# Gated attention with its loops written out, the value product in halves, and three tiles of weighted scores

## The chip, the cores and the metric

The kernel runs on one core of a Trainium2 chip. Its time is the device time of one execution in microseconds (us); lower is better. The engines are TensorE (PE; the profile shows its weight loads apart, as PEld), VectorE (DVE), ScalarE (ACT), GpSimd (POOL) and SyncE (SP), which issues the transfers.

## What is computed

A network of four layers on an image batch of 2 x 48 x 48 tokens with 384 channels: a selective scan, a gated attention, a box similarity and an attention with relative positions, each behind a group norm and added to its input. The change touches the second layer only. For each of its 24 heads (2 images x 12 heads of 32 channels, 2304 tokens):

```
p = softmax(scale * q @ k.T)                 # per query
w = p * gate(query, key)                     # gate: a product of 120-row factors
w = w / (sum over queries + 1e-8)            # here: keys on the partitions
out = w.T @ v
```

The kernel needs two passes over the scores. The first has queries on the partitions and finds each query's maximum and sum of exponentials; they become a bias per query, split in three bf16 rows. The second has keys on the partitions; the bias enters as three more rows of the product.

## The kernel before

`gated_attention` works a head in 18 tiles (QT) of 128 rows, and each tile in five chunks of columns (NC), four of 464 and one of 448. PSUM has eight banks: two for scores of the first pass (SCORE_A), two for those of the second (SCORE_B), two for gates (GATE), and two for the head's output (O_BANK and the next).

Work of three heads is woven together by `steps`. In one step, while head `h` makes its first pass, head `two` ends its second pass (its last six tiles, AHEAD) and then head `one` begins its own (its first 12 tiles). `pair` works two tiles. The order in a step is: `sums` (DVE and ACT work on `one`), a pair, `logs` (two ACT table loads and five small DVE operations), a pair, `turn` (PE turns the bias), a pair, `flush` (the last weighing and value product of `two`, and the copy to `osb`), `attend`, an opening pair, and then an inner loop of five turns, a pair each. Heads 2 to 22 and thus three steps at a time are an outer loop of seven rounds; the steps 0, 1 and 23 and two last ones are written out.

For each chunk the engines do the following, with semaphores between them:

- PE: `keys` (second pass, two matmuls, L2203), `score` (first pass, two matmuls, L2195), `weights` of the chunk before (the gate, one matmul, L2212). All go through `product` (L2185). In a tile's last chunk comes `values` (L2217) of the tile before: for each of the two output banks (o) four matmuls of 128x32 by 128x288 in float32, one for each quarter of the output's partitions.
- DVE: the maximum of the score (L2356), a small step of `scale_values` in chunks 1 to 3 (L2341, L2345, L2348), and `weigh` of the chunk before (L2332), which multiplies gate and exponential into `w`.
- ACT: the exponential of the keys' score into `e` (L2284), then that of the first pass with its sum (L2287).

A score waits until the exponential of the score two chunks before has freed its bank; keys likewise. `w` has two slots, and the first weighing of a tile waits until the product of the tile two before is out (`s_output`). SP (L2121 to L2170) stores a head's output, writes and reads back the bias rows and loads the operands of the head three ahead.

Of the kernel before, what the change touches and what calls it, by code (L numbers as in the profile page):

```python
# [12 lines left out]
L = H * W  # L13
# [1986 lines left out]
def gated_attention(nc, nhb, dh, loads, score_sets, gate, v_dram, att_out, bias_dram, identb):  # L2000
# [21 lines left out]
    NA = len(SCORE_A)  # L2022
    EB = NC
    bias_rows = score_sets[0][2]
    with Phase(nc, "at1") as ph:
# [5 lines left out]
        w = ph.sb("w", [128, 2, L])  # L2031
        vs = ph.sb("vs", [128, 2, dh])
# [12 lines left out]
        dpart = ph.sb("dpart", [128, 2, NC])  # L2045
        djunk = ph.sb("djunk", [128, 2, NC])
        zero = ph.sb("zero", [128, 2])
        dsum = ph.sb("dsum", [128, 2])
        drec = ph.sb("drec", [128, 2])
# [12 lines left out]
        def bank(first, k, c):  # L2062

            return ps[:, first[(NC * k + c) % len(first)], 0:chunks[c][1]]
# [7 lines left out]
        def steps(eng, pair, sums=nothing, logs=nothing, turn=nothing, flush=nothing, begin=nothing,  # L2072
                  attend=nothing, end=nothing):

            def step(h, one, two):
                begin(h)
                if one:  # L2080
                    sums(one)
                if h or two:
                    pair(h, 0, two, QT - AHEAD, False)
                if one:
                    logs(one)
                if h or two:
                    pair(h, 2, two, QT - AHEAD + 2, False)
                if one:
                    turn(one, h)
                if h or two:  # L2090
                    pair(h, 4, two, QT - AHEAD + 4, False)
# [10 lines left out]
            def head(n, i=0):  # L2102
                return Head(n + 3 * i, n % 3, i + n // 3)

            step(head(0), None, None)
            step(head(1), head(0), None)
            rounds, left = (nhb - 2) // 3, (nhb - 2) % 3
            with eng.Fori(0, rounds) as i:
                for u in range(2, 5):
                    step(head(u, i), head(u - 1, i), head(u - 2, i))  # L2110
            for u in range(nhb - left, nhb):
                step(head(u), head(u - 1), head(u - 2))
            step(None, head(nhb - 1), head(nhb - 2))
            step(None, None, head(nhb - 1))

        with nc.Block() as block:
# [4 lines left out]
            def _(sp):  # L2121
# [42 lines left out]
                rounds = (nhb - 3) // 3  # L2164
                with sp.Fori(0, rounds) as i:
                    for u in range(3):
                        step(Head(3 * i + u + 1, (u + 1) % 3, None), Head(3 * i + u, u, None), True)
                for n in range(3 * rounds, nhb - 1):
                    step(Head(n + 1, (n + 1) % 3, None), Head(n, n % 3, None), n + 3 < nhb)
# [8 lines left out]
            def _(pe):  # L2178
                pe.sem_inc(s_output, 2)
# [15 lines left out]
                def score(h, t, k_, c):  # L2195


                    pe.wait_ge(s_exped, CHUNKS * h.n + NC * t + (c + 1))
                    for n, (q, k, rows) in enumerate(score_sets):
                        last = product(bank(SCORE_A, k_, c), q, k, rows, h.buf, t, c, n == 0, n == len(score_sets) - 1)  # L2200
                    last.then_inc(s_scored, 1)

                def keys(h, t, k_, c):  # L2203


                    pe.wait_ge(s_keys_exped, CHUNKS * h.n + NC * t + (c + 1))
                    for n, (q, k, rows) in enumerate(score_sets):
                        last = product(bank(SCORE_B, k_, c), k, q, rows + (3 if n == 0 else 0), h.buf, t, c, n == 0,
                                       n == len(score_sets) - 1)
                    last.then_inc(s_keys_scored, 1)  # L2210

                def weights(h, t, k, c):  # L2212

                    pe.wait_ge(s_weighted, CHUNKS * h.n + NC * t + (c + 5 - len(GATE)))
                    product(bank(GATE, k, c), gate[1], gate[0], gate[2], h.buf, t, c, True, True).then_inc(s_gate, 1)

                def values(h, t, k, o, start=False, stop=False):  # L2217
# [10 lines left out]
                def pair(a, ta, b, tb, opening):  # L2228
                    for k in range(2):
                        first = opening and k == 0  # L2230
                        for c in range(NC):
                            if b:
                                keys(b, tb + k, k, c)
                            if a:
                                score(a, ta + k, k, c)

                            if b and c:
                                weights(b, tb + k, k, c - 1)
                            elif b and not first:
                                weights(b, tb + (k - 1), 1 - k, NC - 1)  # L2240
                            if not b:
                                continue
                            if c == NC - 1 and not first:
                                if opening:

                                    pe.wait_ge(s_output_taken, b.n + 1)
                                for o in range(NO):
                                    values(b, tb + (k - 1), 1 - k, o, start=opening)
# [18 lines left out]
                steps(pe, pair, turn=turn, flush=flush, begin=begin, attend=attend)  # L2267

            @block.scalar
            def _(act):  # L2270
                act.sem_inc(s_exped, NA)
                act.sem_inc(s_keys_exped, 2)
# [3 lines left out]
                def pair(a, ta, b, tb, opening):  # L2276
                    for k in range(2):
                        for c in range(NC):
                            if b:
# [4 lines left out]
                                act.activation(e[:, (NC * k + c) % EB, 0:chunks[c][1]], bank(SCORE_B, k, c), ACT.Exp).then_inc(s_keys_exped, 1)  # L2284
                            if a:
                                act.wait_ge(s_max_taken, CHUNKS * a.n + NC * (ta + k) + (c + 1))
                                act.activation(junk[:, (NC * k + c) % NA, 0:chunks[c][1]], bank(SCORE_A, k, c), ACT.Exp,  # L2287
                                               bias=nmax[:, ta + k, c:c + 1],
# [19 lines left out]
                steps(act, pair, sums=sums, logs=logs, turn=turn)  # L2308

            @block.vector  # L2310
            def _(dve):
# [12 lines left out]
                def weigh(h, t, k, c):  # L2324
# [5 lines left out]
                    dve.wait_ge(s_keys_exped, n_b + 3)  # L2330
                    dve.wait_ge(s_gate, n_b + 1)
                    dve.scalar_tensor_tensor(w[:, k, part(c)], bank(GATE, k, c), 1.0,  # L2332
                                             e[:, (NC * k + c) % EB, 0:chunks[c][1]], ALU.mult, ALU.mult,
                                             accum_out=dpart[:, k, c:c + 1]).then_inc(s_weighted, 1)

                def scale_values(h, t, k, step):
# [14 lines left out]
                def pair(a, ta, b, tb, opening):  # L2351
                    for k in range(2):
                        for c in range(NC):
                            if a:
                                dve.wait_ge(s_scored, CHUNKS * a.n + NC * (ta + k) + (c + 1))
                                dve.tensor_reduce(nmax[:, ta + k, c:c + 1], bank(SCORE_A, k, c), AX.X, ALU.max,  # L2356
# [3 lines left out]
                            first = opening and k == 0  # L2360
                            if 0 < c <= 3 and not first:
                                scale_values(b, tb + (k - 1), 1 - k, c - 1)
                            if c:
                                weigh(b, tb + k, k, c - 1)
                            elif not first:
                                weigh(b, tb + (k - 1), 1 - k, NC - 1)
# [22 lines left out]
                def flush(two):  # L2389
                    weigh(two, QT - 1, 1, NC - 1)  # L2390
                    for step in range(3):
                        scale_values(two, QT - 1, 1, step)
                    dve.wait_ge(s_output, QT * two.n + (QT + 2))
# [4 lines left out]
                steps(dve, pair, sums=sums, logs=logs, flush=flush)  # L2398
# [570 lines left out]
```

## Time and profile before

| | us |
|---|---|
| median of 3 runs | 9721.48 (9720.16 to 9724.07) |
| profiled execution, its own time | 9713.73 |
| its span, first to last instruction | 9712.0 |
| stage of the gated attention in it | 3109 to 6268 |
| PE, DVE, ACT busy over the span | 7632.8, 6865.8, 4642.9 |
| mean granted clock of TensorE | 0.902 |

A row of the order of time shows the start, the duration, the engine, the line, the operation and what it writes and reads; in brackets stands how long the engine had been idle and what ended that. Matmuls are pipelined, so their durations overlap; their starts carry the argument. "issue" as a releaser is time in which the engine waited for nothing that the profile shows. Half of TensorE's full clock is 1.2 GHz, full is 2.4 GHz.

### The profile page before, as it was taken

How to read it: one execution, taken by the hardware profiler on the slowest of the kernel's cores; microseconds unless marked ns; L12 is line 12 of the kernel's file. 1: busy time of each engine (PE TensorE's matmuls, PEld its weight loads, DVE VectorE, ACT ScalarE, POOL GpSimd, SP SyncE). 2: the span in 40 equal slices, each digit the busy share in tenths (PEclk: the TensorE clock that was granted, in tenths of full speed). 3: DMA queues.
4: the chain of work that ended last, by engine and by line, in shares of the span. 5: the costliest groups of instructions: out<-in, count | busy, mean ns of one | idle time of the engine just before them, and what ended most of it. 6: DMA issues, size and time to landing. Idle time of an engine off the chain costs nothing. (4 is left out here: it accounts for less than half of the span.)

```text
span 9712.0 us, 148866 instructions
## 1 busy us (share of the span) xinstructions
PE 7632.8 (79%) x40308; PEld 3450.9 (36%) x40308; DVE 6865.8 (71%) x13906; ACT 4642.9 (48%) x9120; POOL 1695.9 (17%) x1484
## 2 busy tenths in 40 slices
PE   4956777776684899999999999834655699999994
PEld 2522333333342233333333333322344344444442
DVE  4868999995344688888888888659522466666662
ACT  0273333332123788888888888510247222222230
POOL 0005777773131000000000000031234000000000
PEclk9968999998795799999999999967765799999996
DMA  4146666663363011111111101131532443444425
GB/s 164 44 167 203 195 193 195 192 188 121 136 212 96 2 29 30 30 30 30 30 30 30 30 19 26 65 132 44 235 102 55 94 80 77 89 78 80 86 48 180
DMA packets 427100, 938.97 MB, mean 97 GB/s; under 512 B 140029, under 2 KB 263861, under 8 KB 397688
## 3 DMA queue, kind: packets, MB, share of 16 engines
q1 hardware_dynamic: 421400, 925.71, 33.2%
q10 hardware_dynamic: 5184, 7.08, 0.2%
q8 instruction: 238, 3.90, 0.2%
q14 instruction: 278, 2.28, 0.1%
HBM read 679.86 MB, written 252.72 MB: 96 GB/s over the span
## 5 line engine op out<-in xcount | busy, mean ns | idle before, releaser
L2356 DVE TENSOR_REDUCE at_nmax<-at_ps 128x464 f32 (+3 forms) x2160 | 1371.5, 635 | 404.5 <-PE at_ps L2185 394.7
L2287 ACT ACTIVATE at_junk<-at_ps,at_nmax 128x464 bf16<-128x464 f32 (+1 forms) x2160 | 1394.7, 646 | 395.9 <-DVE at_nmax L2356 362.7
L2332 DVE SCALAR_TENSOR_TENSOR at_w<-at_ps,at_e 128x464 f32<-128x464 f32 (+1 forms) x2160 | 1354.7, 628 | 29.2 <-PE at_ps L2185 23.3
L2284 ACT ACTIVATE at_e<-at_ps 128x464 f32<-128x464 f32 (+1 forms) x2160 | 1185.0, 549 | 142.0 <-PE at_ps L2185 121.5
L2714 ACT ACTIVATE at_w<-at_ps 128x768 f32<-128x768 f32 x648 | 525.6, 811 | 1341.7 <-PE at_ps L2643 1341.6
L799 POOL TENSOR_TENSOR ss_read<-ss_state,ss_cb 128x768 f32<-128x768 f32 x576 | 1043.2, 1811 | 145.9 <-DVE ss_state L926 109.5
L2751 DVE TENSOR_REDUCE at_nmax<-at_ps 128x1 f32<-128x384 f32 x1296 | 682.5, 554 | 398.1 <-PE at_ps L2617 339.9
L871 ACT ACTIVATE ss_ps<-ss_dt,ss_a_rate 128x768 f32<-128x768 f32 x576 | 521.3, 905 | 918.0 <-DVE ss_state L926 911.9
L2185 PE MATMUL at_ps<-at_ka,at_qa 96*128 96x464 bf16 (+1 forms) x2160 | 814.4, 377 | 168.0 <-ACT at_junk L2287 68.3
L834 PE MATMUL ss_ps<-ss_read,ss_idn 128*128 128x512 f32 (+1 forms) x2304 | 841.0, 490 | 34.3 <-POOL ss_read L799 34.3
L2185 PE MATMUL at_ps<-at_qa,at_ka 99*128 99x464 bf16 (+1 forms) x2160 | 783.9, 363 | 73.6 <-ACT at_e L2284 45.2
L2185 PE MATMUL at_ps<-at_kb,at_qb 96*128 96x464 bf16 (+1 forms) x2160 | 805.2, 373 | 0.0
L2185 PE MATMUL at_ps<-at_gi,at_gj 120*128 120x464 bf16 (+1 forms) x2160 | 782.4, 362 | 1.4 <-DVE at_w L2332 0.8
L2185 PE MATMUL at_ps<-at_qb,at_kb 96*128 96x464 bf16 (+1 forms) x2160 | 779.8, 361 | 0.0
L926 DVE TENSOR_TENSOR_SCAN ss_state<-ss_ps,ss_carry,ss_drive 128x768 f32<-128x768 f32 x384 | 691.6, 1801 | 0.0
L2788 DVE TENSOR_TENSOR at_acc<-at_acc,at_w 128x768 f32<-128x768 f32 x576 | 548.5, 952 | 166.3 <-ACT at_w L2714 159.0
L2643 PE MATMUL at_ps<-at_q,at_k 64*128 64x384 f32 x2592 | 594.1, 535 | 0.0
L1218 POOL MEMSET box_pad<- 128x4992 f32 x1 | 4.3, 4263 | 3340.2 <-POOLq L64 3340.2
L814 PE MATMUL ss_ps<-ss_pb,ss_sl 96*128 96x512 bf16 (+1 forms) x1152 | 286.7, 331 | 376.6 <-DVE ss_drive L910 331.4
L910 DVE TENSOR_TENSOR ss_drive<-ss_ps,ss_du 128x768 f32<-128x768 f32 x576 | 533.6, 926 | 7.0 <-issue 6.1
L2222 PE MATMUL at_ps<-at_w,at_vs 128*32 128x288 f32 x6912 | 509.5, 413 | 35.3 <-DVE at_vs L2348 35.3
L834 PEld LDWEIGHTS ss_ps<-ss_read,ss_idn 128*128 128x128 f32 x2304 | 394.3, 190 | 397.6 <-issue 277.9
(214 smaller groups left out, 11577.4 us busy)
## 6 DMA issues: line engine op xcount, KB each, us to landing
ss_cb<-c_rows SPq DMA_DIRECT2D x1152, 192.0 KB, 3.4
split<-ps_p SPq DMA_DIRECT2D x72, 576.0 KB, 6.1
gn_x<-x SPq DMA_DIRECT2D x12, 2304.0 KB, 18.9
plain<-ps_y SPq DMA_DIRECT2D x24, 1152.0 KB, 4.2
at_rel<-rel_h SPq DMA_DIRECT2D x108, 216.0 KB
xn<-gn_x SPq DMA_DIRECT2D x9, 2304.0 KB, 9.6
at_xs<-split SPq DMA_DIRECT2D x36, 576.0 KB
at_xs<-split SPq DMA_DIRECT2D x36, 432.0 KB
```

The costliest lines, as they stand in the source:

```text
L799: pool.tensor_tensor(read[:, r, :], state[:, r, :], cb[:, r, :], ALU.mult).then_inc(s_product, 1)
L834: last = pe.matmul(y_ps[:, at:at + w], idn[:, :], read[:, r, at:at + w], start=False, stop=stop, skip_group_check=True)
L910: dve.tensor_tensor(drive[:, r, :], b_ps, du[:, (KINDS * k + t) % 2, HL * h:HL * (h + 1)], ALU.mult).then_inc(s_drive, 1)
L926: dve.tensor_tensor_scan(state[:, r, :], decay[r % 2], drive[:, r, :], before, ALU.mult, ALU.add).then_inc(s_state, 1)
L2185: return pe.matmul(out, cols(ops[lhs][0:rows, buf, :], 128)[:, tile, :], ops[rhs][0:rows, buf, part(c)], start=start, stop=stop)
L2284: act.activation(e[:, (NC * k + c) % EB, 0:chunks[c][1]], bank(SCORE_B, k, c), ACT.Exp).then_inc(s_keys_exped, 1)
L2287: act.activation(junk[:, (NC * k + c) % NA, 0:chunks[c][1]], bank(SCORE_A, k, c), ACT.Exp, bias=nmax[:, ta + k, c:c + 1], accum_out=zsum[: ...
L2332: dve.scalar_tensor_tensor(w[:, k, part(c)], bank(GATE, k, c), 1.0, e[:, (NC * k + c) % EB, 0:chunks[c][1]], ALU.mult, ALU.mult, accum_out ...
L2356: dve.tensor_reduce(nmax[:, ta + k, c:c + 1], bank(SCORE_A, k, c), AX.X, ALU.max, negate=True).then_inc(s_max_taken, 1)
L2643: last = pe.matmul(bank(B_BANK + NSUB * (b % 2) + sub), tile(k32[rows, rk, :], m), q32[rows, r, :], start=False, stop=True, skip_group_che ...
L2751: dve.tensor_reduce(nmax[:, a // NKC, a % NKC:a % NKC + 1], bank(A_BANK + a % 2), AX.X, ALU.max, negate=True).then_inc(s_max_taken, 1)
L2788: dve.tensor_tensor(acc[:, u % 2, :], acc[:, u % 2, :], w[:, b % WB, :], ALU.add).then_inc(s_acc, 1)
```

## The change

- The inner loop, the outer loop and SP's loop are written out, so every wait has a constant. `pair(a, ta, b, tb, opening)` becomes `run(a, ta, b, tb, tiles, opening)` over any number of tiles, indexed by the true tile `t`.
- `values(h, t, o)` is called by halves: half 0 of tile t-1 behind the fifth chunk of tile t, half 1 of tile t-2 behind the second chunk of tile t. `flush` issues the half that is left over.
- `w`, `vs` and the small tiles beside them have three slots (WB) in place of two, and `s_output` starts at three.
- Banks, the order of all other work, and what is computed stay.

```
-        w = ph.sb("w", [128, 2, L])
-        vs = ph.sb("vs", [128, 2, dh])
+        w = ph.sb("w", [128, WB, L])
+        vs = ph.sb("vs", [128, WB, dh])
...
-                    pair(h, AHEAD, one, 0, True)
-                    with eng.Fori(1, (QT - AHEAD) // 2) as i:
-                        pair(h, AHEAD + 2 * i, one, 2 * i, False)
+                    run(h, AHEAD, one, 0, QT - AHEAD, True)
...
-            with eng.Fori(0, rounds) as i:
-                for u in range(2, 5):
-                    step(head(u, i), head(u - 1, i), head(u - 2, i))
-            for u in range(nhb - left, nhb):
-                step(head(u), head(u - 1), head(u - 2))
+            for n in range(2, nhb):
+                step(head(n), head(n - 1), head(n - 2))
...
-                pe.sem_inc(s_output, 2)
+                pe.sem_inc(s_output, WB)
...
+                def values(h, t, o):
 
                     if o == 0:
                         pe.wait_ge(s_values, QT * h.n + t + 1)
+                        if t == 0:
+
+                            pe.wait_ge(s_output_taken, h.n + 1)
                     for g in range(G):
-                        last = pe.matmul(ps[g * dh:(g + 1) * dh, O_BANK + o, 0:OS], vs[:, k, :],
-                                         w[:, k, g * OW + o * OS:g * OW + (o + 1) * OS],
-                                         start=start, stop=stop, skip_group_check=True)
+                        last = pe.matmul(ps[g * dh:(g + 1) * dh, O_BANK + o, 0:OS], vs[:, t % WB, :],
+                                         w[:, t % WB, g * OW + o * OS:g * OW + (o + 1) * OS],
+                                         start=t == 0, stop=t == QT - 1, skip_group_check=True)
                     if o == NO - 1:
                         last.then_inc(s_output, 1)
...
+                def run(a, ta, b, tb, tiles, opening):
+
+                    for n in range(NC * tiles):
+                        k, c = n // NC, n % NC
+                        t = tb + k
+                        if b:
+                            keys(b, t, c)
+                        if a:
+                            score(a, ta + k, c)
+                        if not b:
+                            continue
+                        if c:
+                            weights(b, t, c - 1)
+                        elif t:
+                            weights(b, t - 1, NC - 1)
+                        if c == NC - 1 and t >= 1:
+                            values(b, t - 1, 0)
+                        if c == 1 and t >= 2:
+                            values(b, t - 2, 1)
...
                 def flush(two):
-                    weights(two, QT - 1, 1, NC - 1)
+                    weights(two, QT - 1, NC - 1)
+                    values(two, QT - 2, 1)
                     for o in range(NO):
-                        values(two, QT - 1, 1, o, stop=True)
+                        values(two, QT - 1, o)
```

## Rows read from the trace of the kernel before

**Rows 1.** The page: busy time, share of the span, instructions of each engine.
```profile
PE 7632.8 (79%) x40308; PEld 3450.9 (36%) x40308; DVE 6865.8 (71%) x13906; ACT 4642.9 (48%) x9120; POOL 1695.9 (17%) x1484
```

**Rows 2.** The attention stage: us, busy PE, PEld, DVE, ACT, POOL, clock, DMA.
```profile
3109.00:6268.00 3159.00, 2915.48 (x17736) 1092.02 (x17736) 2635.27 (x8448) 2627.23 (x6624) 0.00 (x0) 0.97 0.10 26
```

**Rows 3.** Waits from 3400 to 6150 us: total, times, longest.
```profile
DVE at_nmax L2356 <- PE at_ps L2185: 283.9, 329, 1.9
```

**Rows 4.** Order of time, a tile outside the inner loop.
```profile
4008.26 0.36 PE L2185 MATMUL at_ps<-at_ka,at_qa 96*128 96x448 bf16 x1
...
4008.64 0.36 PE L2185 MATMUL at_ps<-at_gi,at_gj 120*128 120x464 bf16 x1
...
4008.93 1.18 PE L2222 MATMUL at_ps<-at_w,at_vs 128*32 128x288 f32 x16
...
4010.45 0.36 PE L2185 MATMUL at_ps<-at_ka,at_qa 96*128 96x464 bf16 x1
...
4011.04 0.64 DVE L2356 TENSOR_REDUCE at_nmax<-at_ps 128x1 f32<-128x464 f32 x1 [0.72 <-PE at_ps L2185]
...
4011.43 0.36 PE L2185 MATMUL at_ps<-at_ka,at_qa 96*128 96x464 bf16 x1
...
4011.72 0.65 ACT L2287 ACTIVATE at_junk<-at_ps,at_nmax 128x464 bf16<-128x464 f32 x1 [0.51 <-DVE at_nmax L2356]
...
4013.32 0.64 DVE L2356 TENSOR_REDUCE at_nmax<-at_ps 128x1 f32<-128x464 f32 x1
...
4014.79 0.36 PE L2185 MATMUL at_ps<-at_ka,at_qa 96*128 96x448 bf16 x1
...
4015.47 0.93 PE L2222 MATMUL at_ps<-at_w,at_vs 128*32 128x288 f32 x11
```

**Rows 5.** The same, a tile inside the inner loop.
```profile
4058.15 1.18 PE L2222 MATMUL at_ps<-at_w,at_vs 128*32 128x288 f32 x16
...
4059.66 0.36 PE L2185 MATMUL at_ps<-at_ka,at_qa 96*128 96x464 bf16 x1
...
4060.36 0.64 DVE L2356 TENSOR_REDUCE at_nmax<-at_ps 128x464 f32 x1 [0.87 <-PE at_ps L2185]
...
4061.15 0.65 ACT L2287 ACTIVATE at_junk<-at_ps,at_nmax 128x464 bf16<-128x464 f32 x1 [0.73 <-DVE at_nmax L2356]
...
4064.92 1.18 PE L2222 MATMUL at_ps<-at_w,at_vs 128*32 128x288 f32 x16
```

**Rows 6.** Weight loads of the second and third round of a value product.
```profile
4009.20 0.13 PEld L2222 LDWEIGHTS at_ps<-at_w,at_vs 128*32 128x32 f32 x4
...
4009.45 0.13 PEld L2222 LDWEIGHTS at_ps<-at_w,at_vs 128*32 128x32 f32 x4
```

**Rows 7.** The maximum of maxima at four steps' starts, DVE.
```profile
3861.95 0.25 DVE L2372 TENSOR_REDUCE at_nm<-at_nmax 128x18 f32<-128x90 f32 x1 [0.35 <-ACT at_junk L2287]
...
3987.98 0.25 DVE L2372 TENSOR_REDUCE at_nm<-at_nmax 128x18 f32<-128x90 f32 x1 [0.35 <-ACT at_junk L2287]
...
4115.89 0.25 DVE L2372 TENSOR_REDUCE at_nm<-at_nmax 128x18 f32<-128x90 f32 x1 [2.23 <-issue]
...
4244.10 0.25 DVE L2372 TENSOR_REDUCE at_nm<-at_nmax 128x18 f32<-128x90 f32 x1 [0.35 <-ACT at_junk L2287]
```

**Rows 8.** PE's first matmul at the start of an outer round.
```profile
4116.90 0.37 PE L2185 MATMUL at_ps<-at_qa,at_ka 99*128 99x464 bf16 x1 [3.41 <-issue]
```

**Rows 9.** Output copies of heads 0 and 21, DVE.
```profile
3395.74 0.76 DVE L2396 COPY at_osb<-at_ps 128x576 f32<-128x576 f32 x1 [1.30 <-PE at_ps L2222]
...
6074.04 0.76 DVE L2396 COPY at_osb<-at_ps 128x576 f32<-128x576 f32 x1 [1.30 <-PE at_ps L2222]
```

**Rows 10.** Waits in the other attention, 7700 to 9400 us: total, times, longest.
```profile
PEld at_ps L2656 <- issue: 204.2, 732, 0.5
```

**Rows 11.** PE behind the logarithms, in two heads.
```profile
4005.47 0.37 PE L2185 MATMUL at_ps<-at_qa,at_ka 99*128 99x464 bf16 x1 [1.96 <-ACT at_e L2284]
...
6042.69 0.57 PE L2185 MATMUL at_ps<-at_qa,at_ka 99*128 99x464 bf16 x1 [1.96 <-ACT at_e L2284]
```

More of the change, by code:

```diff
@@ L2060, in gated_attention, with bank @@
         tps = ps[:, :, :].bitcast(BF16)[:, SCORE_A[0], 0:128]
-        def bank(first, k, c):
-            return ps[:, first[(NC * k + c) % len(first)], 0:chunks[c][1]]
+        def bank(first, t, c):
+            return ps[:, first[(NC * t + c) % len(first)], 0:chunks[c][1]]
         def part(c):
@@ L2070, in nothing, with steps @@
             pass
-        def steps(eng, pair, sums=nothing, logs=nothing, turn=nothing, flush=nothing, begin=nothing,
+        def steps(eng, run, sums=nothing, logs=nothing, turn=nothing, flush=nothing, begin=nothing,
                   attend=nothing, end=nothing):
@@ L2082, in step @@
                 if h or two:
-                    pair(h, 0, two, QT - AHEAD, False)
+                    run(h, 0, two, QT - AHEAD, 2, False)
                 if one:
@@ L2086, in step @@
                 if h or two:
-                    pair(h, 2, two, QT - AHEAD + 2, False)
+                    run(h, 2, two, QT - AHEAD + 2, 2, False)
                 if one:
@@ L2090, in step @@
                 if h or two:
-                    pair(h, 4, two, QT - AHEAD + 4, False)
+                    run(h, 4, two, QT - AHEAD + 4, 2, False)
                 if two:
@@ L2162, in step @@
                         load(two.n + 3, two.buf)
[L2164 to L2168, printed above, removed]
+                for n in range(nhb - 1):
                     step(Head(n + 1, (n + 1) % 3, None), Head(n, n % 3, None), n + 3 < nhb)
@@ L2193, in begin, with score @@
                         pe.sem_inc(s_begun, 1)
-                def score(h, t, k_, c):
+                def score(h, t, c):
                     pe.wait_ge(s_exped, CHUNKS * h.n + NC * t + (c + 1))
                     for n, (q, k, rows) in enumerate(score_sets):
-                        last = product(bank(SCORE_A, k_, c), q, k, rows, h.buf, t, c, n == 0, n == len(score_sets) - 1)
+                        last = product(bank(SCORE_A, t, c), q, k, rows, h.buf, t, c, n == 0, n == len(score_sets) - 1)
@@ L2201, in score, with keys @@
                     last.then_inc(s_scored, 1)
-                def keys(h, t, k_, c):
+                def keys(h, t, c):
                     pe.wait_ge(s_keys_exped, CHUNKS * h.n + NC * t + (c + 1))
                     for n, (q, k, rows) in enumerate(score_sets):
-                        last = product(bank(SCORE_B, k_, c), k, q, rows + (3 if n == 0 else 0), h.buf, t, c, n == 0,
+                        last = product(bank(SCORE_B, t, c), k, q, rows + (3 if n == 0 else 0), h.buf, t, c, n == 0,
@@ L2209, in keys, with weights @@
                                        n == len(score_sets) - 1)
                     last.then_inc(s_keys_scored, 1)
[L2212 removed]
+                def weights(h, t, c):
                     pe.wait_ge(s_weighted, CHUNKS * h.n + NC * t + (c + 5 - len(GATE)))
[L2215 to L2217 removed]
+                    product(bank(GATE, t, c), gate[1], gate[0], gate[2], h.buf, t, c, True, True).then_inc(s_gate, 1)
@@ L2271, in _, with run @@
                 act.sem_inc(s_exped, NA)
-                act.sem_inc(s_keys_exped, 2)
+                act.sem_inc(s_keys_exped, NB)
                 act.sem_inc(s_warm, 1)
                 act.wait_ge(s_zero, 2)
-                def pair(a, ta, b, tb, opening):
-                    for k in range(2):
+                def run(a, ta, b, tb, tiles, opening):
+                    for k in range(tiles):
                         for c in range(NC):
@@ L2306, in turn @@
                     act.activation(bturned[:, :], tps, ACT.Copy).then_inc(s_turned, 1)
-                steps(act, pair, sums=sums, logs=logs, turn=turn)
+                steps(act, run, sums=sums, logs=logs, turn=turn)
             @block.vector
@@ L2349, in scale_values, with run @@
                                           ALU.mult).then_inc(s_values, 1)
-                def pair(a, ta, b, tb, opening):
-                    for k in range(2):
+                def run(a, ta, b, tb, tiles, opening):
+                    for k in range(tiles):
                         for c in range(NC):
@@ L2389, in flush @@
                 def flush(two):
-                    weigh(two, QT - 1, 1, NC - 1)
+                    weigh(two, QT - 1, NC - 1)
                     for step in range(3):
-                        scale_values(two, QT - 1, 1, step)
-                    dve.wait_ge(s_output, QT * two.n + (QT + 2))
+                        scale_values(two, QT - 1, step)
+                    dve.wait_ge(s_output, QT * two.n + (QT + WB))
                     dve.wait_ge(s_output_stored, two.n + 1)
                     dve.tensor_copy(osb[:, :, :], ps[:, O_BANK:O_BANK + NO, 0:OS]).then_inc(s_output_taken, 1)
-                steps(dve, pair, sums=sums, logs=logs, flush=flush)
+                steps(dve, run, sums=sums, logs=logs, flush=flush)
 def relative_attention(nc, nhb, dh, q, k, plain_q, plain_k, rel_w, rel_h, v_dram, att_out, sum_out, bias_dram, ind, ind_a, identb):
```

70 lines of the change are left out of this document (26 added, 44 removed).

## The prediction

> **What bounds the kernel now.** The page comes first: TensorE (PE), VectorE (DVE) and ScalarE (ACT) are busy for 79%, 71% and 48% of the span [rows 1]. No engine bounds the whole, and the edit touches one stage only, so the next view is the stretch of that stage. The gated attention runs from 3109 to 6268 us, and in it PE, DVE and ACT are busy for 2915, 2635 and 2627 of 3159 us at a granted clock of 0.97 [rows 2]. Three engines near their limits mean that hand-overs decide. The list of waits over the steady heads shows DVE, the engine with the most to do beside PE, standing 284 us in 329 places until PE's scores are out [rows 3].
>
> The last view is the order of time over one tile (five chunks of columns). A tile that stands outside the inner loop takes 6.54 us from value product to value product (4008.93 to 4015.47) [rows 4]. Its chain can be read off. A score's first matmul is called S, a row maximum (tensor reduce) M, with the chunk's number.
> - S0 at 4010.45, M0 at 4011.04: 0.59 us of matmuls. ACT's exponential follows at 4011.72, 0.68 us after M0. When it is through, the score two chunks on may write the bank: M2 at 4013.32, S4 at 4014.79, 1.47 us [rows 4].
> - S0 to S1 is 0.98 us (five matmuls of about 0.2): the pace of PE when it waits for nothing [rows 4].
> - M0 to M2 is 2.28 us: DVE's own work, two maxima, two weighings, one small step [rows 4].
> - From S4 to the next tile's S0 is 2.19 us (4008.26 to 4010.45 a tile earlier) instead of 0.98: the whole value product adds 1.21 us. It starts at 4008.93, 0.29 us after the gate matmul ahead of it; the keys follow, two matmuls or 0.40 us ahead of S0, at 4010.05 [rows 4].
>
> The sum is 2.28 + 1.47 + 2.19 + 0.59 = 6.53 us, the tile. DVE is idle for 0.72 us of it, always ahead of M0, waiting for the scores that stand behind the value product [rows 4].
>
> The same tile inside the inner loop takes 6.77 us (4058.15 to 4064.92). The hand-overs from PE to DVE and from DVE to ACT are longer: S0 to M0 is 0.70 instead of 0.59, M0 to the exponential 0.79 instead of 0.68 [rows 5, 4]. In the inner loop each wait's value is worked out in a register in every turn, which is where I place the 0.11 us. Two such hand-overs on either side (M2 to S4 over ACT, S0 to M0 over PE and DVE) give 0.22 of the 0.24 us.
>
> **Part 1, loops written out: inner loop.** Steps 1 to 23 hold a head's first passes and the next one's second passes, with 10 tiles in the inner loop each: 230 tiles. Each goes from 6.77 to what an unlooped tile takes.
>
> **Part 2, the value product in halves.** Its matmuls run in four rounds 0.25 us apart (4008.93, 4009.20, 4009.45, the last near 4009.70) [rows 4, 6]. Gate (4008.64) to next keys is 1.41 us with all four [rows 4]; with two rounds it is 1.41 - 0.50 = 0.91, and less the 0.20 which a gate matmul takes anyway, a half costs PE 0.71 us. Two halves are 1.42 where the whole was 1.21: the way in and the way out are paid twice, 0.21 us. The trace has no half product, so bounds: from below half of the whole, 0.605; from above 0.77, at which the split gains nothing (below). I take 0.71, since each of its terms is a row.
>
> The new tile, M0 at 0: S0 -0.59; S1 0.39; then the half that sits behind chunk two, S2 = 0.39 + 0.98 + 0.71 = 2.08; M2 = 2.67 (before 2.28: PE now sets it); S4 = M2 + 1.47 = 4.14 (PE alone would be there at 4.04); the other half, next S0 = 4.14 + 0.98 + 0.71 = 5.83; M0 = 6.42. As a formula it is 5.00 + 2 x half. So 6.77 becomes 6.42: 0.35 x 230 = 80.5 us, of it 54 from the loop and 26 from the halves. DVE still waits, 0.6 us a tile, in two places instead of one; PE becomes the bound (25 matmuls at about 0.2 plus 1.42 is 6.3 of 6.42).
>
> The way into the product is a weight load that nothing covers: 0.29 less 0.20, some 0.1 us, and so is the 128-wide load behind it. The Trainium skill (TensorE: Matmul & The Clock Gate, LDWEIGHTS) counts a weight load by its columns at 1.2 GHz: 27 ns for the product's 32 columns and 107 for the 128 behind it. As an estimate by that page the second way in and out would cost 0.13 instead of 0.21 us, the tile would be 6.34, and the result some 18 us lower than mine.
>
> Six tiles of each head already lie outside the loop, in three pairs that follow a pause (sums, logarithms, turning). There the first half after the pause mostly hides in it, the second tile gains at the near end and gives back at the far one: between 0 and 0.35 us a head, I take 0.25, 5.5 us in all for 22 heads.
>
> **Part 3, three tiles of weighted scores.** It costs nothing and is the cover of part 2. A weighing must wait until the slot's last product is out. With three slots that is the second half of tile t-3, issued in chunk two of tile t-1, a tile earlier. With two slots it would be tile t-2's, behind chunk two of the same tile, and DVE would stand with the next maximum queued behind it. The flush gets the left-over half where PE now sits idle anyway for the last scaled values.
>
> **Part 4, the outer loop.** Three heads are one round. A maximum-of-maxima follows the last by 126.03 us in an undisturbed head (3861.95 to 3987.98), and by 127.91 and 128.21 around the round's end at 4115.89 [rows 7]. There DVE sat 2.23 us and PE 3.41 us with nothing to wait for but the next instruction [rows 7, 8]. Over all, output copies from 3395.74 to 6074.04 are 2678.3 us, 21 heads of 126.03 are 2646.6: 31.7 us is lost to six such ends and some slow-clock stretches [rows 9]. Written out, the jump is gone; I take 30 us. Nothing excludes new stalls from fetching straight code; the nearest row is the other attention, also written out: in 1700 us the longest wait for an instruction ahead of its value products is 0.5 us, in 732 [rows 10]. The Trainium skill (Runtime: NRT & Kernel Launch, Instruction fetch mechanics) says the same: a taken jump breaks the sequential prefetch, straight code streams.
>
> **Part 5, the score-only first step.** 50 of its chunks are looped; each two chunks hold both longer hand-overs, 0.22 us: 25 x 0.22 = 5.5 us. The last steps, values without scores, I put at zero, since the halves take there what the loop gives.
>
> SP's loads and stores keep their order and have no new wait. **Sum:** 80.5 + 5.5 + 30 + 5.5 = 121.5 us. The profiled execution itself took 9713.7 us (span 9712.0), the median of the runs is 9721.5, 0.08% above. So 9592 for a profiled one and 9721.5 - 121.5 = 9600 us for the median.
>
> **Rivals.**
> - A: the halves cost 0.605 each, two rounds hide the switch. The tile is 6.21, 0.21 x 230 = 48 us more, 9550 us. For it: PE pulls loads ahead elsewhere. Against: the gap of 0.29 us stands ahead of every product. 0.11.
> - B: the split gains nothing (half at 0.77 or more, tile 6.54). Left are 0.23 x 230 = 53, 30 and 5.5: 9633 us. 0.09.
> - C: the slow clock comes to every head. Behind the logarithms PE is idle for 1.96 us; at 4005 its clock stays up and the next matmul takes 0.37 us, in step 23 behind the same pause it takes 0.57, at 1.2 instead of 2.4 GHz [rows 11]. Price: six round ends of 4.1 us [rows 7] take 25 of the 31.7 us, and the other 7 belong to two or three such places, so 3 us each; 23 heads, 69 us: 9669. Against: the half behind chunk two fills 0.7 us of that pause. 0.09.
> - D, the change doesn't do what it says: the longer hand-overs stay in straight code and the tile is 6.42 + 0.22 = 6.64. Then 0.13 x 230 = 30 plus 30: 9660 us. Against: the unlooped tiles. 0.04.
> - E, the other sign: straight code outruns its fetch. One exposed refill costs what a round's end costs, 127.91 + 128.21 - 2 x 126.03 = 4.1 us [rows 7]. From 30 of them the gain is gone; at two a head it is 9600 + 46 x 4.1 = 9789 us. For it: PE runs 17736 matmuls in this stage [rows 2] and as many loads, and all of that code is now fetched once through. Against: rows 10 and the unlooped half of each head. 0.05.
>
> **How the numbers follow.** The forecast, 0.62, has its own range 9580 to 9620 (halves of 0.67 to 0.75, part 4 at 20 to 32 us). A, B, C and D are all faster; E holds 0.05, of which 0.01 for a count near 30, which would be no change. A measurement of this kernel can tell about 0.2%, 19 us, from no change. Faster 0.95, within 0.2% 0.01, slower 0.04. The range takes in A and B and reaches almost to C: 9545 to 9655 us.
>
> **What would show it.** Right: value matmuls in groups of 8, the tile at 6.42 us everywhere, DVE's wait for scores split into some 0.4 and 0.2 us a tile, S0 to M0 at 0.59 in all heads, no wait of microseconds for an instruction, a head near 122.3 us, the stage near 3038 us. Wrong: a gate-to-keys time around a half other than 0.91; clock 1.2 GHz in most heads; waits for instructions on PE or DVE; ACT's exponential at 0.79 behind the maximum.

## The result and the profile after

| | before | after |
|---|---|---|
| median of 4 runs, us | 9722.77 (9720.16 to 9724.34) | 9629.22 (9621.32 to 9634.83) |
| profiled execution, its own time | 9713.73 | 9631.45 |
| its span | 9712.0 | 9629.7 |

The ratio of the times is 0.9903, interval 0.9886 to 0.9921: the kernel is 93.6 us faster, where 121.5 were forecast. The time lies in the range 9545 to 9655, and 9 us above the forecast's own 9580 to 9620. By the profiled executions the gain is 82.3 us. What is taken apart here is the two traces.

The page's busy line of the changed kernel, beside [rows 1]:

```profile
PE 7630.2 (79%) x40308; PEld 3437.7 (36%) x40308; DVE 6886.6 (72%) x13906; ACT 4607.3 (48%) x9120; POOL 1692.9 (18%) x1484
```

There are as many instructions as before, and PE is as busy (7632.8 before), while DVE has 21 us more and ACT 36 us less: what went is nearly all idle time. The stage of the changed kernel in one stretch, beside [rows 2], then its score-only first step (us, busy PE, PEld, DVE, ACT, POOL, granted clock, DMA share, GB/s):

```profile
3109.00:6186.00 3077.00, 2904.74 (x17736) 1074.22 (x17736) 2656.02 (x8448) 2592.45 (x6624) 0.00 (x0) 0.97 0.11 27
...
3109.00:3223.00 114.00, 78.75 (x181) 12.30 (x182) 57.44 (x90) 65.55 (x179) 0.00 (x0) 0.50 0.24 56
```

The stage is 82 us shorter (3159 to 3077), so the whole gain lies in it. PE is now busy for 94% of it. The first step runs at a clock of 0.50, half speed, which the prediction never looked at. Its first maximum before and after, DVE in order of time:

```profile
3110.49 1.33 DVE L2356 TENSOR_REDUCE at_nmax<-at_ps 128x1 f32<-128x464 f32 x2 [23.06 <-PE at_ps L2185]
```

```profile
3113.49 1.33 DVE L2351 TENSOR_REDUCE at_nmax<-at_ps 128x1 f32<-128x464 f32 x2 [20.65 <-PE at_ps L2175]
```

So the changed kernel's stage began 3.0 us later, behind the loads of its operands. This start lies between 3109.0 and 3115.5 us over the traces of this case, and it differs by 5 us between two traces of one kernel. The step's own work, up to the maximum of maxima at 3225.90 before and at 3223.53 now, went from 115.4 to 110.0 us.

One tile of the changed kernel in order of time, beside [rows 4, 5]:

```profile
4560.71 0.69 PE L2215 MATMUL at_ps<-at_w,at_vs 128*32 128x288 f32 x8
...
4561.74 0.36 PE L2175 MATMUL at_ps<-at_ka,at_qa 96*128 96x464 bf16 x1
...
4562.33 0.64 DVE L2351 TENSOR_REDUCE at_nmax<-at_ps 128x1 f32<-128x464 f32 x1 [0.17 <-PE at_ps L2175]
...
4562.72 0.36 PE L2175 MATMUL at_ps<-at_ka,at_qa 96*128 96x464 bf16 x1
...
4563.01 0.65 ACT L2280 ACTIVATE at_junk<-at_ps,at_nmax 128x464 bf16<-128x464 f32 x1 [0.19 <-DVE at_nmax L2351]
...
4563.40 0.69 PE L2215 MATMUL at_ps<-at_w,at_vs 128*32 128x288 f32 x8
...
4564.43 0.36 PE L2175 MATMUL at_ps<-at_ka,at_qa 96*128 96x464 bf16 x1
...
4565.02 0.64 DVE L2351 TENSOR_REDUCE at_nmax<-at_ps 128x1 f32<-128x464 f32 x1 [0.33 <-PE at_ps L2175]
...
4566.49 0.36 PE L2175 MATMUL at_ps<-at_ka,at_qa 96*128 96x448 bf16 x1
...
4567.17 0.69 PE L2215 MATMUL at_ps<-at_w,at_vs 128*32 128x288 f32 x8
...
4568.79 0.64 DVE L2351 TENSOR_REDUCE at_nmax<-at_ps 128x1 f32<-128x464 f32 x1 [0.17 <-PE at_ps L2175]
```

The two value rows behind chunk five are 6.46 us apart (4560.71 to 4567.17), where [rows 5] have 6.77. The chain is the predicted one: S0 (4561.74) to M0 (4562.33) 0.59; M0 to ACT's exponential 0.68; M0 to M2 (4565.02) 2.69; M2 to S4 (4566.49) 1.47; S4 to the next M0 2.30. A half stands twice, in groups of 8. S1 (4562.72) to S2 (4564.43) is 1.71 us instead of 0.98: a half costs PE 0.73. DVE's idle time ahead of maxima is 0.17 and 0.33, once each a tile.

The waits over the steady heads of the changed kernel, 3400 to 6100 us (total, times, longest), beside [rows 3]:

```profile
DVE at_nmax L2351 <- PE at_ps L2175: 206.7, 628, 2.1
...
PEld at_ps L2175 <- issue: 320.8, 717, 0.9
...
PEld at_ps L2245 <- issue: 34.4, 22, 1.6
```

DVE's wait for scores went from 284 us in 329 places (277 in 321 over the stretch shown here) to 207 us in 628: twice as many, each shorter. The waits of microseconds for an instruction are gone. The longest on PE's queue of loads is 0.9 us, and 1.6 us once a head at the turning's load; that one is the turning's pause, which PE's own row below puts down to ACT. In the same stretch of the kernel before, PE and DVE each had six real ones:

```profile
PE at_ps L2185 <- issue: 19.9, 6, 3.6
DVE at_nm L2372 <- issue: 14.8, 6, 2.7
```

But not all of what they cost came back. The output copies of heads 0, 5, 6, 7, 8 and 21 of the changed kernel, beside [rows 9]:

```profile
3391.01 0.76 DVE L2391 COPY at_osb<-at_ps 128x576 f32<-128x576 f32 x1 [1.30 <-PE at_ps L2215]
...
4016.39 0.76 DVE L2391 COPY at_osb<-at_ps 128x576 f32<-128x576 f32 x1 [1.30 <-PE at_ps L2215]
4139.35 0.76 DVE L2391 COPY at_osb<-at_ps 128x576 f32<-128x576 f32 x1 [1.30 <-PE at_ps L2215]
4263.88 0.76 DVE L2391 COPY at_osb<-at_ps 128x576 f32<-128x576 f32 x1 [1.30 <-PE at_ps L2215]
4388.33 0.76 DVE L2391 COPY at_osb<-at_ps 128x576 f32<-128x576 f32 x1 [1.30 <-PE at_ps L2215]
...
5994.47 0.76 DVE L2391 COPY at_osb<-at_ps 128x576 f32<-128x576 f32 x1 [1.30 <-PE at_ps L2215]
```

A quiet head takes 122.96 us (4016.39 to 4139.35), others 124.45 to 124.53, and some of the first 126. From head 0 to head 21 it is 2603.46 us; 21 quiet heads are 2582.2, so 21.3 us are lost. Before it was 31.7: by its output copies some 24 of them stood at the six round ends and 7 behind the logarithms of four other heads. So about 14 us have come that were not there. A place of it, in the head that ends at 4388, PE in order of time:

```profile
4359.30 0.36 PE L2175 MATMUL at_ps<-at_gi,at_gj 120*128 120x464 bf16 x1
...
4359.72 0.59 PE L2175 MATMUL at_ps<-at_qb,at_kb 96*128 96x464 bf16 x1
```

A matmul takes 0.59 us instead of 0.36: the granted clock has fallen from 2.4 to 1.2 GHz. Between the copies of heads 0 and 21 there are 10 such spells before, one behind each of the 6 round ends and 4 behind the logarithms, and 13 after, 7 behind the logarithms and 6 behind the turning. Most cost some 1.5 us: the way over the logarithms is 10.15 us with a spell and 8.67 without, that over the turning 9.79 and 8.22. PE had paused before each of them, and the fall comes up to 1.6 us after it has restarted; in the head above the pause of 1.83 us ended at 4358.27. Here are the logarithms and the turning of one head (PE, order of time):

```profile
4605.66 0.37 PE L2175 MATMUL at_ps<-at_qa,at_ka 99*128 99x464 bf16 x1 [1.82 <-ACT at_e L2276]
...
4615.58 0.69 PE L2215 MATMUL at_ps<-at_w,at_vs 128*32 128x288 f32 x8
...
4617.38 0.22 PE L2245 MATMUL at_ps<-at_idb,at_bparts 128*128 128x128 bf16 x1 [1.11 <-ACT at_junk L2280]
...
4620.03 0.69 PE L2215 MATMUL at_ps<-at_w,at_vs 128*32 128x288 f32 x8
```

The logarithms' pause is 1.82 us, where [rows 11] have 1.96: the half did not fill 0.7 of it. Around the turning PE idles for 1.11 us, where it was 0.54 before, and the half of chunk two (4620.03) comes when PE is already late: from the half ahead of the turning to the next one behind chunk five it is 8.22 us (4615.58 to 4623.80, the product after the last row). The same stretch took 7.74 before.

### The profile page after: what moved, and what is told of

Its sections match the earlier page's. It is cut to its first block and busy times, and to the rows that moved or that the text cites. A ratio compares the mean times of both kernels' runs of the same rounds, so it can differ in the third digit from the quotient of the medians.

```text
span 9629.7 us, 129203 instructions
## 1 busy us (share of the span) xinstructions
PE 7630.2 (79%) x40308; PEld 3437.7 (36%) x40308; DVE 6886.6 (72%) x13906; ACT 4607.3 (48%) x9120; POOL 1692.9 (18%) x1484
## 5 line engine op out<-in xcount | busy, mean ns | idle before, releaser
L2351 DVE TENSOR_REDUCE at_nmax<-at_ps 128x1 f32<-128x464 f32 (+1 forms) x2160 | 1370.3, 634 | 317.4 <-PE at_ps L2175 306.7
L2215 PE MATMUL at_ps<-at_w,at_vs 128*32 128x288 f32 x6912 | 597.1, 420 | 26.3 <-DVE at_vs L2343 26.3
```

Source lines behind the costliest of these rows:

```text
L2351: dve.tensor_reduce(nmax[:, ta + k, c:c + 1], bank(SCORE_A, ta + k, c), AX.X, ALU.max, negate=True).then_inc(s_max_taken, 1)
```

## The experiments

Each stands beside runs of the kernel before on the same chip. Ratios are to those, and all kernels compute the same output.

**The halves alone.** Everything of the change but the split: both halves behind chunk five, as in the kernel before.

```
                         if c == NC - 1 and t >= 1:
                             values(b, t - 1, 0)
-                        if c == 1 and t >= 2:
-                            values(b, t - 2, 1)
+                            values(b, t - 1, 1)
...
                     weights(two, QT - 1, NC - 1)
-                    values(two, QT - 2, 1)
```

> The changed kernel with the whole value product of tile t-1 behind chunk five, all loops written out, three slots. Theory (the loop's longer hand-overs and the product's delay are separate terms): tiles at 6.54 us everywhere, S0 to M0 at 0.59, the tile behind the turning at 7.74 us instead of 8.22, so a quiet head is 126.03 - 10 x 0.23 = 123.7 us against 122.96 with halves, and the kernel 16 us slower than with halves, near 9645 us. Rival (the halves bring nothing, all comes from the written-out code): a head of 123.0 and the same time as with halves.

Measured: 9642.61 us (9637.51 to 9646.54), ratio 0.9909 (0.9893 to 0.9924). Value products and output copies in order of time:

```profile
4549.75 1.18 PE L2215 MATMUL at_ps<-at_w,at_vs 128*32 128x288 f32 x16
...
4556.28 0.94 PE L2215 MATMUL at_ps<-at_w,at_vs 128*32 128x288 f32 x12
```

```profile
3891.40 0.76 DVE L2389 COPY at_osb<-at_ps 128x576 f32<-128x576 f32 x1 [1.30 <-PE at_ps L2215]
4015.10 0.76 DVE L2389 COPY at_osb<-at_ps 128x576 f32<-128x576 f32 x1 [1.30 <-PE at_ps L2215]
```

Away from the pauses a tile takes 6.53 us, as the unlooped tile of [rows 4] does, and a quiet head 123.70. So writing out the inner loop gives the predicted 0.24 us a tile to the hundredth. A head gets 2.3 us shorter (126.03 to 123.7) and not 2.4, as the stretch over the turning takes 7.82 us, where 7.74 was expected. The halves give 0.07 us a tile and 0.75 us a head, 12 to 13 us in all (9642.6 against 9629.2, and against 9630.65 of the kernel with two slots below, on the same chip as this one), where 26 and part of 5.5 were forecast. The clock takes some of it back: this kernel's heads 0 to 21 take 14.6 us more than 21 quiet ones, with 10 slow spells, all behind the logarithms, and those of the changed kernel 21.3 us with 13.

**The loops in parts.** The kernel before with only the outer loop and SP's loop written out; the inner loop and the whole product stay.

```
-            rounds, left = (nhb - 2) // 3, (nhb - 2) % 3
-            with eng.Fori(0, rounds) as i:
-                for u in range(2, 5):
-                    step(head(u, i), head(u - 1, i), head(u - 2, i))
-            for u in range(nhb - left, nhb):
-                step(head(u), head(u - 1), head(u - 2))
+            for n in range(2, nhb):
+                step(head(n), head(n - 1), head(n - 2))
```

> The kernel before with its outer loop and SP's loop written out, inner loop and whole value product kept. Theory (the stalls for instructions belong to the jump back over a whole round): the six stalls of 2 to 4 us are gone, tiles in the inner loop stay at 6.77, a quiet head at 126.03; 15 to 25 us faster than before, 9698 to 9708 us. Rival (any loop exit costs once the code behind it isn't in reach): a stall behind each head's inner loop, 23 x 3 to 4 us, slower than before, near 9800 us.

Measured: 9715.17 us (9712.98 to 9724.32), ratio 0.9989 (0.998 to 0.9998), 12.8 us below the kernel before on that chip, where 9698 to 9708 was expected. Its waits for an instruction, its copies, and PE behind the logarithms in one head; then a score's first matmul and its maximum in the inner loop:

```profile
PEld at_ps L2177 <- issue: 148.9, 374, 0.5
```

```profile
3778.93 0.76 DVE L2388 COPY at_osb<-at_ps 128x576 f32<-128x576 f32 x1 [1.30 <-PE at_ps L2214]
...
3904.98 0.76 DVE L2388 COPY at_osb<-at_ps 128x576 f32<-128x576 f32 x1 [1.30 <-PE at_ps L2214]
...
4002.50 0.57 PE L2177 MATMUL at_ps<-at_qa,at_ka 99*128 99x464 bf16 x1 [1.96 <-ACT at_e L2276]
...
4033.80 0.76 DVE L2388 COPY at_osb<-at_ps 128x576 f32<-128x576 f32 x1 [1.30 <-PE at_ps L2214]
```

```profile
4554.54 0.36 PE L2177 MATMUL at_ps<-at_ka,at_qa 96*128 96x464 bf16 x1
...
4555.24 0.64 DVE L2348 TENSOR_REDUCE at_nmax<-at_ps 128x464 f32 x1 [0.76 <-PE at_ps L2177]
```

The long waits for an instruction are gone (PE and DVE have none), and they were the round's jump: the inner loop of two tiles, which is still here, shows none. A quiet head stays at 126.05 us. But from head 0 to 21 there are 12 spells at 1.2 GHz, all behind the logarithms and some of them longer (the head that ends at 4033.80 takes 128.82), and these heads take 25.8 us more than quiet ones, against 31.7 before. What the stalls cost came back for the most part as a slow clock. The pause is 1.96 us in the head at 4002, where the clock fell, and in the first of [rows 11], where it did not: the length of the pause alone does not decide.

The last two rows bear on the 0.11 us. In this kernel's inner loop each wait is worked out from one register, the inner loop's, and S0 to M0 is 0.70 us. The tile of [rows 4] lies inside the outer loop of the kernel before, so its waits are worked out from one register too, and it has 0.59. Waits in registers are thus not enough for the longer hand-over. What only the inner loop has is the tile's number in a register, and with it the addresses: there the rows of the maximum show no shape for its output. Which part of that costs the 0.11 us was not tried.

**Two slots in place of three.**

```
-    NA, NB, WB = len(SCORE_A), len(SCORE_B), 3
+    NA, NB, WB = len(SCORE_A), len(SCORE_B), 2
```

> The changed kernel with two slots of weighted scores instead of three. Theory as the prediction put it: the first weighing of a tile waits for the half behind chunk two of the same tile, DVE stands and M2 is late: with that half starting 0.4 + 0.29 us behind S1 and running 0.69 us it ends 1.77 us behind M0, where the weighing would start at 1.72. If the theory is right in kind the tile grows by 0.2 us or more and the kernel by 50 us or more. Rival (worked out now from those rows): 0.1 us of wait that PE's own lateness at M2 covers, the tile stays at 6.46 and the time within 5 us of the changed kernel.

Measured: 9630.65 us (9627.05 to 9635.53), ratio 0.9898 (0.9883 to 0.9914). Against 9629.22 of the changed kernel that is nothing, and a quiet head takes 122.95 us. The place where it had to show, in order of time:

```profile
4183.71 0.64 DVE L2351 TENSOR_REDUCE at_nmax<-at_ps 128x1 f32<-128x464 f32 x1 [0.17 <-PE at_ps L2175]
...
4184.78 0.69 PE L2215 MATMUL at_ps<-at_w,at_vs 128*32 128x288 f32 x8
...
4185.54 0.64 DVE L2325 SCALAR_TENSOR_TENSOR at_w<-at_ps,at_e 128x464 f32<-128x464 f32 x1
...
4186.40 0.64 DVE L2351 TENSOR_REDUCE at_nmax<-at_ps 128x1 f32<-128x464 f32 x1 [0.21 <-PE at_ps L2175]
```

The weighing that needs the slot starts at 4185.54, when the half that began at 4184.78 is out. M2 comes 2.69 us after M0 as with three slots, because it waits for PE's scores in any case: DVE still stands 0.21 us ahead of it, where it stood 0.33 with three. The third slot costs nothing and brings nothing: part 3 of the prediction took it for a cover that the halves need, and they do not.

**The half of the turning, moved.** The half behind chunk two of tile 16, the first behind the turning, is issued ahead of the turning instead, in PE's pause of 1.11 us.

```
+                if two:
+                    pause(two)
                 if one:
                     turn(one, h)
...
-                        if c == 1 and t >= 2:
+                        if c == 1 and t >= 2 and t != QT - 2:
                             values(b, t - 2, 1)
...
+                def pause(two):
+                    values(two, QT - 4, 1)
```

> The changed kernel with the half that sat behind chunk two of the tile after the turning (tile 14's second half) moved into the pause ahead of the turning, where PE waits 1.1 us for ACT. Theory (that half delays the restart, since PE is what restarts last there): the gap over the turning goes from 8.22 to 7.8 us, a quiet head from 122.96 to 122.5, and with PE's pause shorter the clock no longer falls there (six falls of about 1.5 us): 9 to 18 us faster than the changed kernel, 9612 to 9620 us. Rival: the half only moves and the turning starts later: no change.

> The kernel with the half in the turning's pause once more, to stand on the same chip as the two others: 9614 us, within 4.

Measured: 9614.12 us (9611.3 to 9617.47), ratio 0.988 (0.9865 to 0.9896), and once more, beside the next kernel, 9611.43 (9610.32 to 9614.74), ratio 0.989 (0.9873 to 0.9906). PE in order of time:

```profile
4599.14 1.18 PE L2217 MATMUL at_ps<-at_w,at_vs 128*32 128x288 f32 x16
...
4600.94 0.22 PE L2247 MATMUL at_ps<-at_idb,at_bparts 128*128 128x128 bf16 x1 [0.63 <-ACT at_junk L2285]
...
4606.95 0.69 PE L2217 MATMUL at_ps<-at_w,at_vs 128*32 128x288 f32 x8
```

The turning's stretch is 7.81 us (4599.14 to 4606.95) instead of 8.22, PE's pause 0.63 instead of 1.11, and a quiet head 122.53 instead of 122.96. By the traces heads 0 to 21 take 19.7 us less: 0.43 x 21 = 9 us of that, and the other 10.7 go with the spells, of which 7 are left, all behind the logarithms.

**A filler in the logarithms' pause.** On top of the last kernel PE adds, behind chunk two of tile 14, a whole value product with zero weights into the running sums: 16 matmuls that change nothing.

```
+                def filler(t, o):
+                    for g in range(G):
+                        pe.matmul(ps[g * dh:(g + 1) * dh, O_BANK + o, 0:OS], zv[:, :],
+                                  w[:, t % WB, g * OW + o * OS:g * OW + (o + 1) * OS],
+                                  start=False, stop=False, skip_group_check=True)
...
+                        if c == 1 and t == QT - AHEAD + 2:
+                            filler(t - 2, 0)
+                            filler(t - 2, 1)
```

> As the kernel with the half moved into the turning's pause, and in the pause behind the logarithms PE also gets one whole value product with zero weights (16 matmuls, 1.1 us, adding zero to the output banks). Theory (the falls of PE's clock are set off by that 1.8 us pause and each costs 1.2 to 1.5 us or more): no more spells of matmuls at 0.59 us in the steady heads, every head at 122.5, some 10 us faster than without the filler, near 9604 us. Rival (the clock falls for another reason, or the filler delays the restart): the spells stay, the same time or slower.

> The kernel with both pauses filled once more, on the chip of the one with the first step filled: 9601 us, within 4.

Measured: 9601.02 us (9594.41 to 9604.19), ratio 0.9876 (0.9859 to 0.9892), and again 9598.96 (9595.68 to 9605.33), ratio 0.9874 (0.9858 to 0.9891); on the first chip 10.4 us below the kernel without it. Its copies of heads 0 and 21, and PE at the logarithms of one head:

```profile
3389.46 0.76 DVE L2408 COPY at_osb<-at_ps 128x576 f32<-128x576 f32 x1 [1.30 <-PE at_ps L2220]
...
5963.37 0.76 DVE L2408 COPY at_osb<-at_ps 128x576 f32<-128x576 f32 x1 [1.30 <-PE at_ps L2220]
```

```profile
4584.44 1.18 PE L2228 MATMUL at_ps<-at_w,at_zv 128*32 128x288 f32 x16
...
4586.95 0.37 PE L2180 MATMUL at_ps<-at_qa,at_ka 99*128 99x464 bf16 x1 [0.85 <-ACT at_e L2293]
```

From head 0 to 21 it is 2573.91 us, 21 times 122.57: no head differs from another, and no matmul of these heads takes 0.59 us. The filler's own price is 0.04 us a head (122.53 to 122.57), because it stands where PE would wait for ACT: the pause is 0.85 us instead of 1.82. With both pauses filled the 21.3 us over quiet heads of the changed kernel are gone together with the spells, so they were the clock behind pauses. Why the same pause drops the clock in some heads and not in others stays open, and whether it is the shorter pause or the added work that keeps it up was not told apart.

**The first step.** On top of the last kernel, two matmuls into a gate bank that nobody reads follow each score while there is no second pass to work on.

```
                         if not b:
+                            for r in range(2):
+                                product(bank(GATE, ta + k, c), score_sets[1][0], score_sets[1][1], score_sets[1][2],
+                                        a.buf, ta + k, c, True, True)
                             continue
```

> As the kernel with both pauses filled, and in the first step, where only the first pass of head 0 runs and PE is mostly idle at 1.2 GHz (two chunks take 2.46 us), PE also writes two matmuls that nobody reads into a gate bank for each chunk. Theory (PE's clock follows what PE does, and the chain score, maximum, exponential is shorter at 2.4 GHz): the clock is up in the first step, two chunks take about 2.06 us, 45 x 0.4 = 18 us faster, near 9583 us. Rival: the extra matmuls stand in front of the score or the clock stays at 1.2 GHz, and with four matmuls of 0.39 us a chunk the step gets longer: 15 us slower.

Measured: 9583.59 us (9582.73 to 9585.97), ratio 0.9858 (0.9841 to 0.9874), 15.4 below the kernel without them on the same chip. The first step's first maximum and its window without them:

```profile
3113.89 1.34 DVE L2368 TENSOR_REDUCE at_nmax<-at_ps 128x1 f32<-128x464 f32 x2 [21.02 <-PE at_ps L2180]
```

```profile
3114.00:3224.00 110.00, 78.13 (x181) 11.77 (x180) 57.41 (x91) 66.13 (x180) 0.00 (x0) 0.50 0.21 48
```

And with them, with the maximum of maxima at the end:

```profile
3111.68 0.64 DVE L2371 TENSOR_REDUCE at_nmax<-at_ps 128x1 f32<-128x464 f32 x1 [21.01 <-PE at_ps L2180]
...
3206.39 0.25 DVE L2387 TENSOR_REDUCE at_nm<-at_nmax 128x18 f32<-128x90 f32 x1 [0.79 <-ACT at_junk L2300]
```

```profile
3112.00:3206.00 94.00, 83.15 (x360) 28.69 (x359) 57.10 (x90) 65.81 (x179) 0.00 (x0) 0.97 0.23 55
```

With more for PE to do, the step takes 94.7 us from its first maximum instead of 110.1 (3113.89 to 3223.95), because the granted clock is 0.97 instead of 0.50. These 15.4 us are the whole difference of the medians. This is the best version: 139 us below the kernel before on its chip.

There is no time for the kernel that keeps the outer loop and has only the inner one written out: its program for ACT needs more than the 54 registers at hand. That the jump back of the round makes the stalls is thus shown by taking the outer loop away, and not by bringing it back.

## Why the prediction was right, and where it missed

- **Direction and size.** Right, with 28 us too much by the medians. By the traces the last output copy comes 84 us earlier (6183.88 instead of 6267.89), though the stage began 3 us later, so the stage's own work is 87 us shorter. The terms below account for that: of 121.5 us, 15 are missing in the quiet heads and 20 in part 4, which leaves 86.5. The 7 us between 87 and 93.6 lie between the profiled executions and the medians, and no trace shows where.
- **What bounds.** Right: hand-overs set the tile, and after the change PE is the bound as forecast, busy for 94% of the stage; M2 moved from 2.28 to 2.69 us behind M0 (2.67 forecast), and the other links of the chain kept theirs.
- **Part 1, inner loop.** Right in size: the tile with the loop written out and the whole product is 6.53 us, and in the changed kernel ACT's exponential follows the maximum by 0.68 again. The cause that it named, waits worked out in a register, is not enough: inside the outer loop such waits went with 0.59 and 0.68 us. What else of the inner loop costs the 0.11 us stays open.
- **Part 2, halves.** The mechanism is right; a half costs 0.73 us, not 0.71, and by the prediction's formula 5.00 + 2 x 0.73 the tile is 6.46, as measured. That is 0.04 x 230 = 9 us less. The Trainium skill (TensorE: Matmul & The Clock Gate, LDWEIGHTS) counts a weight load by its columns, from which the prediction worked out 6.34 us as an estimate. The trace does not agree: the halves' 32-column float32 loads take 108 ns on average (6312 of them from 3400 to 6100 us) instead of 27, and the measured 6.46 decides.
- **Part 2, pairs outside the loop.** The step that failed: "the first half after the pause mostly hides in it", 0.25 us a head gained. At the logarithms it gives nothing (8.66 before, 8.67 after, from product to product). At the turning PE is the last to restart, so a half put behind chunk two delays everything behind it: 7.74 became 8.22, 0.48 lost. Of these 0.08 came with the loops written out, since the stretch is 7.82 with the whole product too, and 0.40 with the half; moving the half ahead of the turning gave 0.43 a head back. With the 0.04 us of each tile these make a head 122.96 instead of 122.3, 0.7 x 22 = 15 us.
- **Part 3, slots.** Wrong in what it said of two slots, without effect on the sum: the weighing comes 0.10 us later with two, and DVE's wait ahead of M2 takes that up.
- **Part 4, outer loop.** The jump's stalls are gone as forecast, and the straight code shows no new one; the Trainium skill (Runtime: NRT & Kernel Launch, Instruction fetch mechanics) states that a taken branch breaks the sequential prefetch and that long straight code is streamed, and the trace agrees: PE stood 3.0 to 3.6 us at each jump back, and in 2700 us of straight code no wait for an instruction is above 0.9 us but for the pause at the turning. But of 30 us only 31.7 - 21.3 = 10.4 arrived. The step that failed is that the 31.7 would vanish with the jumps: the heads then fell to 1.2 GHz more often (13 times instead of 10), and the loops-in-parts kernel shows it without the rest of the change, 25.8 us lost in 12 spells without a stall.
- **Part 5.** Right: 5.5 us forecast for the first step, 5.4 measured from its first maximum to its maximum of maxima (115.4 to 110.0 us), though the step runs at a clock of 0.50 in both kernels. It ends only 2.4 us earlier, since it began 3.0 later.
- **Rivals.** A is false (a half is not 0.605) and so is B as a mechanism, though its 9633 lies 4 us from the time: the halves do give, 12 to 13 us, and the loops gave 85.4 us (9727.99 to 9642.61 on one chip), where B had 88.5. C is right in kind and was put too low in chance: the clock falls in 11 of 21 heads, at some 1.5 us a fall, and not in every head at 3. Its price stood on two or three places with 7 us before; there are four, with 1.2 to 2.4 us each. Its counter, that the half fills 0.7 us of the pause, failed: 1.96 became 1.82 only. It also did not look at the turning, where 6 of the 13 falls are. D and E are false.

## What to carry to other kernels

A tile's time can be worked out to a few hundredths from the chain of starts in one tile, and an edit is then a term in it. What stands at pauses must be costed apart: ask which engine restarts last there, and put split-off work in the pause of that engine, not behind it. When the steady part gets faster, look at the granted clock behind every pause again, since what a stall cost may come back as a slower clock. Here a half moved into one pause and work that changes nothing in the other removed all of it, the latter for 0.04 us a head. And before you subtract the ends of a step in two traces, subtract their starts.

## What the runs showed of the hardware

- PE's clock fell behind pauses of 1.82 us (the logarithms, 7 times) and of 1.11 and 0.37 us (the turning, 6 times) in 11 of 21 heads, with matmuls of 0.59 us instead of 0.36 and some 1.5 us lost each time; behind the same pause of 1.96 us it fell in some heads of the kernel before and stayed in others.
- PE with less to do ran at 0.50 of its clock throughout the score-only step; two useless matmuls a chunk raised it to 0.97 and shortened the step from 110.1 to 94.7 us.
- A product of eight 128x32 by 128x288 float32 matmuls costs PE's stream 0.73 us, one of sixteen 1.21: the way in and out is 2 x 0.73 - 1.21 = 0.25 us. A 32-column float32 weight load takes 108 ns on average, a 128-column bf16 one 97 ns.
- A jump back over three heads' code cost PE 3.0 to 3.6 us and DVE 2.2 to 2.7 us; at the jump of the two-tile loop the traces show no such wait.
- Hand-overs were 0.11 us longer where the tile's number is in a register (0.70 us from a score's first matmul to its maximum), and not where only the waits are (0.59).
